# Single-pass scatter in the last stage of an audio tower, with gates in the expert results and one-hot comparisons on VectorE

## The edit

The gate moves from `E_PT` to the expert results: VectorE multiplies by it while it copies bank 6 to `E_v`. The product is split into a part rounded to fp32r (`E_vs[..., 0, :]`, written by ScalarE) and the rest (`E_vs[..., 1, :]`, a subtraction of VectorE). `E_PT` is a pure one-hot matrix in fp32r, made by VectorE's comparisons, so that a scatter matmul is one pass over 256 columns, the two parts side by side; two additions bring them into `h`. The scatter comes one step later (t-10). GpSimd has no work in the stage. The two new arrays lie in the early weights' space, and `wide` begins in it too.

```diff
@@ -565,20 +567,6 @@
             cruise(pool, N, LEAD, U, phase_d)
             finish(N, U, TAIL, phase_d)
 
-            def phase_e(t, r):
-                if isinstance(t, int) and t == 0:
-                    pool.wait_ge(t_slot, NG)
-                b = t - 8
-                if is_live(b, N):
-                    wait(pool, e_O, b - 1)
-                    col = E_col[(r - 8) % 2]
-                    wait(pool, e_PT, NB * (b - 1))
-                    nc.gpsimd.tensor_copy(col, slotcol[:, :, b, :]).then_inc(e_col, 1)
-                    wait_apart(pool, e_col, b + 1, c_set)
-                    for k in range(NB):
-                        nc.gpsimd.tensor_scalar(E_PT[(r - 8) % 2][:, k, :], tokenrow[:, :], col[:, 0, k:k + 1],
-                                                col[:, 1, k:k + 1], ALU.is_equal, ALU.mult).then_inc(e_PT, 1)
-            walk(pool, N, LEADE, UE, 8, phase_e)
 
 
         @block.tensor
@@ -924,21 +912,23 @@
                     last.then_inc(e_X, 1)
                 if live_q:
                     up(1)
-                b = t - 9
-                if is_live(b, N):
-                    pe.wait_ge(e_vt, b + 1)
+                b = t - 10
+                if is_live(b, N):
+                    s = (r - 10) % 2
+                    pe.wait_ge(e_vl, b + 1)
                     pe.wait_ge(e_PT, NB * (b + 1))
                     wait(pe, e_o, b)
                     for c in range(C):
                         for k in range(NB):
-                            last = mm(bank[7][0:P, c * D:(c + 1) * D], E_PT[(r - 9) % 2][:, k, c * P:(c + 1) * P], E_v[:, k, :],
+                            last = mm(bank[7][0:P, c * 2 * D:(c + 1) * 2 * D], E_PT[s][:, k, c * P:(c + 1) * P],
+                                      E_vs[s][:, k, :, :].rearrange("p w d -> p (w d)"),
                                       start=(k == 0), stop=(k == NB - 1))
                     last.then_inc(e_O, 1)
                 if live_q:
                     down(0)
                 if live_q:
                     down(1)
-            walk(pe, N, LEADE, UE, TAILE, phase_e)
+            walk(pe, N, LEADE, UE, TAILE + 1, phase_e)
 
 
         @block.scalar
@@ -1142,6 +1132,11 @@
 
                 if is_live(u, N):
                     gelu(0)
+                b = t - 9
+                if is_live(b, N):
+                    act.wait_ge(e_vt, b + 1)
+                    wait(act, e_O, b - 1)
+                    copy(E_vs[(r - 9) % 2][:, :, 0, :], E_v).then_inc(e_vh, 1)
                 b = t - 1
                 if is_live(b, N):
                     q = ((r - 1) % 8) // 4
@@ -1622,8 +1617,10 @@
                 b = t - 9
                 if is_live(b, N):
                     dve.wait_ge(e_VT, b + 1)
-                    wait(dve, e_O, b)
-                    v.tensor_copy(E_v.rearrange("p n d -> p (n d)"), bank[6][:, 0:NB * D]).then_inc(e_vt, 1)
+                    wait(dve, e_vl, b)
+                    v.tensor_tensor(E_v, bank[6][:, 0:NB * D].rearrange("p (n d) -> p n d", n=NB),
+                                    slotcol[:, 1, b, :].unsqueeze(2).broadcast_to([128, NB, D]),
+                                    ALU.mult).then_inc(e_vt, 1)
                 if is_live(t, N):
                     s = r % 2
                     dve.wait_ge(e_ix[r % IXB], dma_count(t, r % IXB, IXB, 16))
@@ -1647,12 +1644,25 @@
                     down(0)
                 b = t - 9
                 if is_live(b, N):
+                    s = (r - 9) % 2
+                    dve.wait_ge(e_vh, b + 1)
+                    wait(dve, e_O, b - 1)
+                    v.tensor_tensor(E_vs[s][:, :, 1, :], E_v, E_vs[s][:, :, 0, :], ALU.subtract).then_inc(e_vl, 1)
+                b = t - 10
+                if is_live(b, N):
+                    part = bank[7][0:P, :].rearrange("p (c w d) -> p w c d", c=C, w=2)
                     dve.wait_ge(e_O, b + 1)
-                    v.tensor_tensor(h[:, b], bank[7][0:P, 0:C * D].rearrange("p (c d) -> p c d", c=C), h[:, b],
-                                    ALU.add).then_inc(e_o, 1)
+                    v.tensor_tensor(h[:, b], part[:, 0], h[:, b], ALU.add).then_inc(e_o1, 1)
+                    wait_apart(dve, e_o1, b + 1, c_set)
+                    v.tensor_tensor(h[:, b], part[:, 1], h[:, b], ALU.add).then_inc(e_o, 1)
+                b = t - 9
+                if is_live(b, N):
+                    for k in range(NB):
+                        v.tensor_scalar(E_PT[(r - 9) % 2][:, k, :], tokenrow[:, :], slotcol[:, 0, b, k:k + 1],
+                                        None, ALU.is_equal).then_inc(e_PT, 1)
                 if is_live(u, N):
                     down(1)
-            walk(dve, N, LEADE, UE, TAILE, phase_e)
+            walk(dve, N, LEADE, UE, TAILE + 1, phase_e)
 
 
 # ---- launch: one core; inputs and outputs as the reference has them ----
```

In the part left out the arrays and semaphores are declared:

```diff
+        E_PT = [sb(f"E_PT{s}", [128, NB, TP], F32R) for s in range(2)]
+        E_vs = [sb(f"E_vs{s}", [128, NB, 2, D], F32R) for s in range(2)]
...
-        E_PT = [piece(128, NB, TP) for _ in range(2)]
...
-        E_col = [piece(128, 2, NB) for _ in range(2)]
```

## The computation

```python
e = Wg.shape[1]                                   # 8
k = min(max(int(l * C / e), 1), l)                # 61
S = jax.nn.softmax(x @ Wg, axis=-1)
St = jnp.swapaxes(S, 1, 2)
G, I = jax.lax.top_k(St, k)
ex = jnp.take_along_axis(x[:, None], I[..., None], axis=2)
hmid = jax.nn.gelu(jnp.einsum('bekh,ehf->bekf', ex, W1) + b1[None, :, None, :], approximate=False)
out = jnp.einsum('bekf,efh->bekh', hmid, W2) + b2[None, :, None, :]
vals = G[..., None] * out
new_x = jnp.zeros_like(x).at[jnp.arange(b)[:, None, None], I].add(vals)
return new_x                                      # h = h + new_x, all float32
```

## Where the time went without the edit

| | |
|---|---|
| median of 3 runs | 1707.67 us (1705.99 to 1707.81) |
| profiled execution | 1708.81 us, span 1707.0 us |
| busy over the span | TensorE 1537.3 us (90%), VectorE 1369.6 us (80%), ScalarE 928.7 us (54%), GpSimd 1163.8 us (68%) |
| stretch 1400 to 1500 us, busy | TensorE 98.3 us, VectorE 62.6 us, ScalarE 38.0 us, GpSimd 76.2 us; granted TensorE clock 1.00 |
| `E_PT` comparisons (line 579) | 256 on GpSimd, mean 1235 ns |
| scatter matmuls (line 934) | 1024 instructions, 124.2 us busy |

### Profiler output for the unedited kernel

One profiled execution on the slowest core, in us unless ns is written; L12 is line 12 of the kernel. 1 busy time (PEld: TensorE's weight loads), 2 busy tenths in 40 slices (PEclk: granted clock), 3 DMA queues, 4 the chain that ended last, 5 costly groups with the idle time before them and its releaser, 6 DMA issues.

```text
span 1707.0 us, 41081 instructions
## 1 busy us (share of the span) xinstructions
PE 1537.3 (90%) x9745; PEld 1279.9 (75%) x9745; DVE 1369.6 (80%) x5491; ACT 928.7 (54%) x2498; POOL 1163.8 (68%) x2066
## 2 busy tenths in 40 slices
PE   5999999999899989999999888888149999999997
PEld 4999999999788865555555567777138888888886
DVE  4999999999799959999999979999955656666552
ACT  1655655656577746667666667777024333433331
POOL 2777677676588846777777777776025777777777
PEclk8999999999999979999999999999559999999999
DMA  3211011010000000000000000000011111111100
GB/s 88 90 30 31 28 30 31 27 32 23 1 1 0 0 1 1 0 0 0 0 0 0 0 2 0 0 0 0 2 63 53 56 55 56 54 57 55 55 28 26
DMA packets 58428, 41.69 MB, mean 24 GB/s; under 512 B 3938, under 2 KB 57867, under 8 KB 58380
## 3 DMA queue, kind: packets, MB, share of 16 engines
q1 hardware_dynamic: 57304, 40.76, 7.6%
q10 hardware_dynamic: 1076, 0.37, 0.1%
HBM read 32.90 MB, written 8.22 MB: 24 GB/s over the span
## 4 chain that ended last, share of the span: by engine, by line
PE 66%; DVE 18%; issue 6%; ACT 4%; POOL 3%; DVEq 1%; DMA 1%; ACTq 0%; POOLq 0%; SPq 0%
PE bank L674 7%; PE bank L642 7%; PE bank L934 6%; PE bank L900 6%; PE bank L908 5%; PE bank L775 4%; PE bank L922 4%; PE bank L660 3%; PE bank L664 3%; PE bank L684 3%; PE bank L727 3%; ACT narrow L1064 3%; PE bank L782 2%; DVE wvo L1466 2%; DVE wide L1249 2%
## 5 line engine op out<-in xcount | busy, mean ns | idle before, releaser
L579 POOL TENSOR_SCALAR wide<-tokenrow,narrow 128x248 f32<-128x248 f32 x256 | 312.9, 1235 | 10.7 <-POOL narrow L576 9.1
L1140 ACT ACTIVATE narrow<-bank,cols 128x244 f32<-128x244 f32 x256 | 104.8, 460 | 249.2 <-PE bank L900 249.2
L1064 ACT ACTIVATE narrow<-bank,narrow 124x128 f32<-124x128 f32 x512 | 146.2, 374 | 110.3 <-PE bank L782 110.3
L1643 DVE TENSOR_SCALAR wide<-bank,cols 128x244 f32<-128x244 f32 x128 | 60.6, 473 | 163.3 <-PE bank L908 162.0
L775 PE MATMUL bank<-wx,narrow 128*124 128x512 f32 x256 | 127.9, 622 | 26.8 <-DVE wvo L1466 26.8
L674 PEld LDWEIGHTS bank<-wide 128*124 128x124 f32 x1024 | 123.1, 189 | 34.1 <-issue 29.3
L509 POOL TENSOR_TENSOR wide<-wide,narrow 124x512 f32<-124x512 f32 x128 | 130.4, 1040 | 9.2 <-DVE narrow L1291 9.2
L934 PEld LDWEIGHTS bank<-narrow,wide 128*124 128x124 f32 x1024 | 123.0, 189 | 8.6 <-DVE narrow L1626 3.8
L934 PE MATMUL bank<-narrow,wide 128*124 128x128 f32 x1024 | 124.2, 275 | 5.6 <-POOL wide L579 4.0
L674 PE MATMUL bank<-wide 128*124 128x128 f32 x1024 | 124.3, 275 | 4.3 <-ACT wide L977 4.3
L642 PE MATMUL bank<-wide 128*124 128x128 f32 x1024 | 124.0, 275 | 4.6 <-DVE wx L1226 4.6
(11 more groups left out here) (234 smaller groups left out, 4484.6 us busy)
## 6 DMA issues: line engine op xcount, KB each, us to landing
narrow<-idxrows SPq DMA_DIRECT2D x64, 236.4 KB
wide<-in_x_dram SPq DMA_DIRECT2D x64, 64.0 KB
wide<-in_x_dram SPq DMA_DIRECT2D x64, 62.0 KB
out_dram<-h SPq DMA_DIRECT2D x64, 62.0 KB
wide<-in_x_dram SPq DMA_DIRECT2D x64, 61.5 KB
out_dram<-h SPq DMA_DIRECT2D x64, 61.5 KB
w<-in_L_ffn_W_dram SPq DMA_DIRECT2D x1, 1024.0 KB
wide<-in_L_ffn_beta_w_dram SPq DMA_DIRECT2D x1, 512.0 KB
```

The source lines that it names most:

```text
L579: nc.gpsimd.tensor_scalar(E_PT[(r - 8) % 2][:, k, :], tokenrow[:, :], col[:, 0, k:k + 1], col[:, 1, k:k + 1], ALU.is_equal, ALU.mult).then ...
L1064: last = fn(C_t[:, c, e, :], bank[4 + 2 * c][0:P, e * D:(e + 1) * D], ACT.Copy, scale=C_c[s][:, c, E // 2 + e:E // 2 + e + 1])
L1140: fn(E_hm[k][:, f, :], bank[3 + k][:, f * Q4 * K:(f + 1) * Q4 * K], ACT.Gelu, bias=b1col[:, e0 + k, f:f + 1], scale=1.0).then_inc(e_hm, 1)
```

## Forecast, written ahead of the run

The prediction took the loop between VectorE and TensorE to bound the last stage: 1707.7 + 59 (59 steps times 1.0 us) - 4 at the end = 1763 us; it predicted 1762 us, between 1734 and 1788.

## Timing with the edit

Slower: a run takes 5.9% more time than it did.

The changed kernel takes 1808.46 us (median of 4 runs, 1807.82 to 1810.74) against 1707.68 us before: a ratio of 1.0593, 95% interval 1.058 to 1.0607. That is 101 us slower. The profiled execution has a span of 1805.8 us.

The account below looks back on a forecast made before the run.

Parts of the forecast that it names:

- the ring: VectorE from first bias copy to `E_xl` subtraction (1.66 us), then TensorE to the first down product (4.81 us), sets the step.
- What is added to it: New VectorE work between first bias copy and `E_xl` subtraction: 512-wide subtraction, second residual add, four comparisons; 2.2 us more.
- The comparisons: Four VectorE comparisons of 248 columns between first bias copy and `E_xl` subtraction: 0.85 to 1.5 us, say 1.15.
- the subtraction over 512 elements: New VectorE subtraction between first bias copy and `E_xl` subtraction: about 0.65 us, from 0.45 us for 256.
- The saving on TensorE: Sixteen scatter instructions (1.91 us) become eight of 256 columns on TensorE, saving some 0.85 us a batch.
- the 0.3 us a step: Taken off each last-stage step: the loop partly hides behind TensorE, and idle GpSimd speeds VectorE; some 0.3 us.
- The step was forecast at 7.5 us: Steady last-stage step: 6.47 us before, 2.2 more, 0.85 less and some 0.3 less, about 7.5 us.
- 1.0 us, over 54 full steps instead of 59: Last stage: some 59 steps with all of this work, each 1.0 us longer, make 59 us more.
- The end of the stage: Final steps without expert products wait no more for GpSimd; with the extra pipeline step, 4 us off.
- The rival that was named: VectorE's new work fits its idle time, TensorE stays the limit, 0.85 us saved per batch: about 1655 us; faster had chance 0.07.

## Review

### Why the prediction was wrong

The main cause of the 101 us is where the four comparisons stand. VectorE works in program order, and they were put between the first bias copy of a step, which TensorE's down product releases, and the subtraction for `E_xl`, which TensorE's next gather waits for. These two engines form a ring there, and whatever VectorE does in that stretch adds to every step. With the comparisons given back to GpSimd and all else of the change kept, the kernel took 1712.05 us; with them and the new subtraction on VectorE, but ahead of the first bias copy, where VectorE idles 2.2 us a step, it took 1682.68 us, less than the 1707.68 us of before. The same work in the other place took 1808.46 us. In what follows, the 54 full steps are those from the 10th to the 64th subtraction for `E_xl`, in which every part of the pipeline has work.

Point by point:

- That the ring sets the step, and not GpSimd, TensorE's columns or VectorE's total work, was right, and with it the direction. The loss is in the steady steps, VectorE and TensorE wait for each other in every one, and moving the work without removing any took 126 us off.
- VectorE's stretch runs from the first bias copy to the end of the subtraction for `E_xl`. What is added to it was forecast as 2.2 us and measured as 3.67 - 1.66 = 2.0 us. The comparisons were put at 1.15 us and took 1.03 us; the subtraction over 512 elements at 0.65 us and took 0.60 us to the next start.
- The saving on TensorE was forecast as 0.85 us a batch. From the end of the subtraction for `E_xl` to the next first bias copy it was 4.81 us before; in the kernel with the comparisons behind the second bias copy, whose steps are even and mostly at full clock, it is 1453.81 - 1449.82 = 3.99 us. That is 0.82 us saved, so this held as well.
- The first term that was mis-sized is the 0.3 us a step which the sum took off for work hidden behind TensorE and for VectorE's faster operations. What operations in the stretch got faster is already in the 2.0 us, and nothing was hidden: 3.67 + 3.99 = 7.66 us against a measured plain step of 7.68 us. The step was forecast at 7.5 us.
- The steps were also taken as one kind. Each fourth step is longer, 7.16 us before against 6.5, and 8.41 to 8.49 us after against 7.68, since its transposes wait for the second bias copy; with the comparisons moved behind that copy it took 7.68 us like the others. The mean with the clock held up was 7.86 us against 6.65, so 1.21 us more instead of 1.0 us, over 54 full steps instead of 59: 65 us, where 59 were forecast. At full clock the whole kernel was 70 us slower (1778.33 us with filler matmuls in TensorE's idle time).
- The step that was missing altogether, and the largest miss, is TensorE's clock. The sum had no term for it, and so left it at 1.00 with TensorE idle a quarter of the time. It was 0.91 from 1400 to 1660 us. 20 of the 54 full steps had a part at 1.2 GHz in them and took 9.3 to 10.1 us, about 1.5 us more each, which is 30 us; holding the clock up with filler matmuls gave back 1808.46 - 1778.33 = 30 us. This alone put the time outside the range, whose top was 1788 us: with the clock held up the kernel stays inside it. The Trainium skill, TensorE: Matmul & The Clock Gate, section "What's actually happening", states the direction: the default is the throttled state, activity releases the throttle, and how busy the array has been recently decides. The traces agree with this direction: the clock was 1.00 with TensorE 98% busy before, 0.91 with it 75% busy, and 1.00 again with the filler matmuls at 93%. They also show that the busy share alone doesn't settle it: with the comparisons behind the second bias copy it was 0.97 to 1.00 at 76%.
- The end of the stage was forecast 4 us shorter and came out 4 us longer: from the last subtraction for `E_xl` to the end it took 50.6 us before and 54.8 us after. Three steps without gathers did get shorter (5.0 to 5.2 us against 5.5 us). But the first two behind the last gather took 7.5 and 9.1 us instead of 6.4 and 6.3 us, the longer one at a mean clock of 0.81, and the last batches go through a chain of bank 6, multiplication, ScalarE's rounding, subtraction and comparisons at 3.8 us each, where two of the three took 3.2 us before. With the comparisons back on GpSimd the end took 46.2 us, 4.4 us less than before. So the forecast's reason for a shorter end, that nothing waits for GpSimd any more, isn't what the runs show: the end was short with GpSimd still at work. With the comparisons on VectorE it was long even with the filler matmuls, 53.4 us.
- The rival that was named, new work hidden in VectorE's idle time and 0.85 us saved on every batch, was put at about 1655 us. With the subtraction and the comparisons in that idle time the 54 full steps took 6.21 us each instead of 6.65, 0.44 us less, and the kernel 1682.68 us. The second addition was still in VectorE's stretch, and the ring still set the step (2.03 + 4.02 = 6.05 us).

The 98.8 us between the two profiled spans are therefore made of 65.3 us by which the 54 full steps are longer at full clock, 30.7 us of lower clock in them (454.9 - 424.2), 4.2 us at the end, and 1.4 us less at the beginning. Of the 46 us between the forecast of 1762 us and the measured time, about 31 are the clock in the full steps, 8 the end and 6 the length and number of the full steps. Whether the second addition could also leave the ring was not tried.

### What to carry to other kernels

Before work goes to an engine that is busy only 63% of the time, find the ring that sets the step and the place in that engine's program where it idles. The same 1.0 us of comparisons cost 1.03 us a step between the incoming wait and the operation that the other engine waits for, while ahead of the wait they held nothing up: VectorE still waited 0.49 us for TensorE behind them. And when a change makes TensorE idle in every step, put a price on its clock as well: here 30 us on top of 70.

### What the runs showed of the hardware

- How often the clock fell was not a matter of TensorE's busy share alone. With TensorE 75% busy and stretches of up to 2.7 us without a matmul it was 0.91 from 1400 to 1600 us; with it 76% busy and stretches of at most 1.9 us it was 1.00 for most of the time in the profiled run; with filler matmuls (93% busy) it was 1.00, and the kernel 30 us faster for more work. Nor was the longest stretch shown to be what decides: the kernel with stretches of at most 1.9 us, run four times, had a mean clock of 0.963 or 0.964 three times and of 0.949 once, and was 21 us slower or more that once.
- A comparison on GpSimd over 128 x 248 elements took 1235 ns with the multiplication by the gate; with the comparison alone, and fp32r written instead of float32, four took 3.93 us, 0.98 us each. VectorE took 342 ns, and 0.26 us from one start to the next.
- A scatter matmul of 256 columns in fp32r took 1.13 us for eight to the start of the next product, where sixteen float32 instructions took 1.75 us.
